# Half a layer's recurrence prepared in another order: gate products, bias split and state scan moved

## The edit

Four things are done. (1) In `cfc_pe`, a step's 48 products with h are put in another order: ahead of the wait for the second half of h stand 18 of them in place of 24; the 12 others that finish the first half's gates come right behind it, and the remaining 18 last. (2) `bias_dve` is cut in seven pieces, one behind each of the steps 8 to 14. (3) The wait for GpSimd's copy of h stands at the head of a step, no longer ahead of each write of h. (4) The decay weights come from one exponential with scale and bias, of which only the first 128 columns are masked; their product with `Bsb`, the scan and the layout run over 1920 tokens, ahead of the evacuation of the last group's second half, once GpSimd has normalised group 15; `pick` and the two additions into `Wh` come after GpSimd's work on group 16; projection and keeping of group 15 come four slots earlier.

```diff
 def project_out(g, h):
-                pe.wait_ge(ob_split, 4)
+                pe.wait_ge(ob_split, 6)
 ...
-                if k == 18 and ph == 1 and j >= 3:
+                if k == (14 if j == nt + 1 else 18) and ph == 1 and j >= 3:
                     project_b(2 * (j - 3) + 1)
 ...
-                    act.wait_ge(ssm, 3)
-                    act.activation(wt[:], wt[:], AF.Exp).then_inc(exp_done, 1)
+                    act.wait_ge(ssm, 4)
+                    act.activation(wt[:], wt[:], AF.Exp, bias=ecol[:], scale=lna[:]).then_inc(exp_done, 1)
 ...
                 if k == 11 and ph == 1 and j == nt + 1:
-                    ssm_weights()
+                    ssm_first()
 ...
-    CUT = 2048
+    CUT = 1920
     def ssm_begin():
         dve.wait_ge(round_done, 8 * NT1)
         dve.wait_ge(wp_done, 8)
+        dve.tensor_scalar(ecol[:], tofs[:], lna[:], LN1E8, ALU.mult, ALU.add).then_inc(ssm, 1)
 ...
-        dve.tensor_scalar(st_[:, 0:WLEN], wt[:], tofs[:], 0.0, ALU.add, ALU.is_ge).then_inc(ssm, 1)
-        dve.wait_ge(ssm, 1)
-        dve.tensor_scalar(wt[:], wt[:], tofs[:], lna[:], ALU.add, ALU.mult).then_inc(ssm, 1)
-        dve.wait_ge(ssm, 2)
-        dve.tensor_scalar(wt[:], wt[:], LN1E8, 0.0, ALU.add, ALU.min).then_inc(ssm, 1)
+        dve.tensor_scalar(st_[:, 0:P], wt[:, 0:P], tofs[:], 0.0, ALU.add, ALU.is_ge).then_inc(ssm, 1)
+        dve.tensor_scalar(fcol[:], tofs[:], -1.0, None, ALU.mult).then_inc(ssm, 1)
+        dve.wait_ge(ssm, 3)
+        dve.tensor_scalar(wt[:, 0:P], wt[:, 0:P], fcol[:], None, ALU.max).then_inc(ssm, 1)
 ...
+    def ssm_first():
+        dve.wait_ge(exp_done, 1)
+        dve.wait_ge(ssm, 4)
+        dve.scalar_tensor_tensor(wt[:, 0:P], wt[:, 0:P], 1.0, st_[:, 0:P], ALU.min, ALU.mult).then_inc(ssm, 1)
+        dve.wait_ge(xn_done, 16)
+        dve.wait_ge(ssm, 5)
+        dve.wait_ge(bsb_done, 15)
+        dve.scalar_tensor_tensor(wt[:, 0:CUT], wt[:, 0:CUT], 1.0, Bsb[:, 0:CUT], ALU.min, ALU.mult).then_inc(ssm, 1)
+        dve.wait_ge(ssm, 6)
+        dve.tensor_tensor_scan(st_[:, 0:CUT], acol[:].to_broadcast([P, CUT]), wt[:, 0:CUT], carry[:], ALU.mult, ALU.add).then_inc(ssm, 1)
+        dve.wait_ge(ssm, 7)
+        dve.tensor_copy(sJ[:, :, 0:CC], st_[:, 126 - CL:126 - CL + CL * CC].rearrange('p (c k) -> p k c', k=CL))
+
+    def ssm_dve():
+        dve.wait_ge(bias_mm, 1)
 ...
+        dve.wait_ge(xn_done, 17)
         dve.tensor_tensor(pick[:], ...)
 ...
         dve.scalar_tensor_tensor(Wh[:, 0:2, 1024:1536], taS[:, 0:2, :], 0.1, tbS0[:], ALU.mult, ALU.add)
         dve.scalar_tensor_tensor(Wh[:, 2:4, 1024:1536], taS[:, 2:4, :], 0.1, tbS1[:], ALU.mult, ALU.add)
-    def ssm_weights():
-        dve.wait_ge(exp_done, 1)
-        dve.tensor_tensor(wt[:], wt[:], st_[:, 0:WLEN], ALU.mult).then_inc(ssm, 1)
 ...
 def cfc_pe():
             if s:
                 pe.wait_ge(h_done, 2 * (s - 1) + 1)
-                for i, (half, kind) in enumerate(parts):
-                    for at_, c0, r in slots(half, kind):
+                early = slots(1, 0)[:ENTER]        # ENTER = 3
+                for half, kind, ks in ((0, 0, 0), (0, 1, 0), (1, 0, 0), (0, 0, 2), (0, 1, 2), (1, 0, 0), (1, 1, 0), (1, 0, 2), (1, 1, 2)):
+                    i = 2 * half + kind
+                    if (half, kind, ks) == (0, 0, 2):
+                        pe.wait_ge(h_done, 2 * (s - 1) + 2)
+                        early = [z for z in slots(1, 0) if z not in early]
+                    for at_, c0, r in early if (half, kind, ks) == (1, 0, 0) else slots(half, kind):
                         o = gb[i][:, CN * at_:CN * at_ + CN]
-                        for kk in range(2):
-                            pe.matmul(o, Wh[:, kk, c0:c0 + P], h_in[:, kk, :], start=False, stop=False, skip_group_check=True)
-                pe.wait_ge(h_done, 2 * (s - 1) + 2)
-                ...                                 # the same loop for kk 2 and 3
+                        for kk in (ks, ks + 1):
                             mm = pe.matmul(o, Wh[:, kk, c0:c0 + P], h_in[:, kk, :], start=False, stop=kk == 3, skip_group_check=True)
 ...
 def cfc_dve():
         for s in range(NSTEP):
-            if s == 1:
-                bias_dve()
+            if s >= CW + 2:
+                dve.wait_ge(hc_done, s - CW - 1)
 ...
-                if s >= CW + 2:
-                    dve.wait_ge(hc_done, s - CW - 1)
 ...
+            if 8 <= s < 15:
+                bias_dve(s - 8)
+    def bias_dve(n):                    # the same four operations, in seven calls
+        hi, lo = ob32[0:1, :], ob32[32:33, :]
+        if n < 2:
+            dve.memset(obhl[:, 512 * n:512 * n + 512], 0.0).then_inc(ob_split, 1)
+        elif n == 2:
+            dve.wait_ge(ob_split, 2)
+            dve.wait_ge(ob_in, 32)
+            dve.tensor_copy(obhl[0:1, :], hi)
 ...
```

More of the change, by code:

```diff
@@ L210, in build_nc @@
     tofs = small('tofs', 1)
+    ecol = small('ecol', 1)
+    fcol = small('fcol', 1)
     carry = small('carry', 1)
@@ L997, in ffn_act @@
                     round_x(2 * j + 4)
-                if k == 19 and ph == 1 and 3 <= j and 2 * (j - 3) + 1 < 17:
+                if k == (15 if j == nt + 1 else 19) and ph == 1 and 3 <= j and 2 * (j - 3) + 1 < 17:
                     keep_b(2 * (j - 3) + 1)
@@ L1437, in ssm_begin @@
         dve.wait_ge(iota_done, 1)
-        dve.tensor_scalar(st_[:, 0:WLEN], wt[:], tofs[:], 0.0, ALU.add, ALU.is_ge).then_inc(ssm, 1)
-        dve.wait_ge(ssm, 1)
-        dve.tensor_scalar(wt[:], wt[:], tofs[:], lna[:], ALU.add, ALU.mult).then_inc(ssm, 1)
-        dve.wait_ge(ssm, 2)
-        dve.tensor_scalar(wt[:], wt[:], LN1E8, 0.0, ALU.add, ALU.min).then_inc(ssm, 1)
+        dve.tensor_scalar(st_[:, 0:P], wt[:, 0:P], tofs[:], 0.0, ALU.add, ALU.is_ge).then_inc(ssm, 1)
+        dve.tensor_scalar(fcol[:], tofs[:], -1.0, None, ALU.mult).then_inc(ssm, 1)
+        dve.wait_ge(ssm, 3)
+        dve.tensor_scalar(wt[:, 0:P], wt[:, 0:P], fcol[:], None, ALU.max).then_inc(ssm, 1)
+        dve.memset(st_[:, WLEN:WLEN + 16], 0.0)
         dve.wait_ge(bias_in, 2)
@@ L1445, in ssm_begin @@
         dve.tensor_copy(bpad[:, 32:44], bcr[:, 0:12]).then_inc(bias_in, 1)
+    def ssm_first():
[12 more added lines that the diff above has]
+        dve.wait_ge(bias_mm, 1)
+        dve.tensor_copy(bT[:], pM[:, 0:P]).then_inc(bias_rows, 1)
+        dve.wait_ge(bias_rows, 1)
+        dve.tensor_tensor(bT[32:44, :], pM[32:44, 0:P], bT[32:44, :], ALU.subtract).then_inc(bias_rows, 1)
+        dve.tensor_scalar(tofs[:], tofs[:], 2048.0, None, ALU.add)
+        dve.wait_ge(xn_done, 17)
         dve.tensor_tensor(pick[:], idb[:, 0:12].unsqueeze(2).to_broadcast([P, 12, CN]),
@@ L1452, in ssm_begin @@
         dve.scalar_tensor_tensor(Wh[:, 2:4, 1024:1536], taS[:, 2:4, :], 0.1, tbS1[:], ALU.mult, ALU.add)
-    def ssm_weights():
-        dve.wait_ge(exp_done, 1)
-        dve.tensor_tensor(wt[:], wt[:], st_[:, 0:WLEN], ALU.mult).then_inc(ssm, 1)
[L1458 to L1472, removed]
         dve.wait_ge(whx_in, 16)
         dve.wait_ge(bsb_done, 17)
-        dve.tensor_tensor(wt[:, CUT:WLEN], wt[:, CUT:WLEN], Bsb[:, CUT:WLEN], ALU.mult).then_inc(ssm, 1)
-        dve.wait_ge(ssm, 7)
+        dve.scalar_tensor_tensor(wt[:, CUT:WLEN], wt[:, CUT:WLEN], 1.0, Bsb[:, CUT:WLEN], ALU.min, ALU.mult).then_inc(ssm, 1)
+        dve.wait_ge(ssm, 8)
         dve.tensor_tensor_scan(st_[:, CUT:WLEN], acol[:].to_broadcast([P, WLEN - CUT]), wt[:, CUT:WLEN], st_[:, CUT - 1:CUT],
                                ALU.mult, ALU.add).then_inc(ssm, 1)
-        dve.wait_ge(ssm, 8)
+        dve.wait_ge(ssm, 9)
         dve.tensor_copy(sJ[:, :, CC:SJC], st_[:, 126 - CL + CL * CC:126 - CL + CL * SJC].rearrange('p (c k) -> p k c', k=CL))
+        dve.tensor_copy(carry[:], st_[:, 2047:2048])
     NSTEP = CW + CL
+    ENTER = 3
     def cfc_pool():
@@ L1520, in cfc_pe @@
                 pe.wait_ge(h_done, 2 * (s - 1) + 1)
-                for i, (half, kind) in enumerate(parts):
-                    for at_, c0, r in slots(half, kind):
-                        o = gb[i][:, CN * at_:CN * at_ + CN]
-                        for kk in range(2):
-                            pe.matmul(o, Wh[:, kk, c0:c0 + P], h_in[:, kk, :], start=False, stop=False, skip_group_check=True)
-                pe.wait_ge(h_done, 2 * (s - 1) + 2)
[L1527 to L1530, removed]
+                early = slots(1, 0)[:ENTER]
[5 more added lines that the diff above has]
+                    for at_, c0, r in early if (half, kind, ks) == (1, 0, 0) else slots(half, kind):
+                        o = gb[i][:, CN * at_:CN * at_ + CN]
+                        for kk in (ks, ks + 1):
                             mm = pe.matmul(o, Wh[:, kk, c0:c0 + P], h_in[:, kk, :], start=False, stop=kk == 3, skip_group_check=True)
-                    mm.then_inc(gate_mm, 1)
+                    if ks == 2:
+                        mm.then_inc(gate_mm, 1)
     def cfc_act():
@@ L1567, in cfc_dve @@
```

(11 more changed lines are left out.)

## The computation

```python
x = x + 0.5 * ffn(layernorm(x))
x = x + attn(layernorm(x))
x = x + 0.5 * ffn(layernorm(x))

def attn(x):                       # B, S, D, N, H = 4, 4096, 1024, 128, 512
    xn = layernorm(x) * norm_g + norm_b
    A = sigmoid(A_log)             # N values
    B_all = xn @ B_w.T + B_b
    A_pow = A ** arange(S)
    states = A_pow * cumsum(B_all / maximum(A_pow, 1e-8))
    ssm_out = states @ C_w.T + C_b
    def step(h, xt):
        cat = [xt, h]
        ff1, ff2 = tanh(cat @ ff1_w.T + ff1_b), tanh(cat @ ff2_w.T + ff2_b)
        t = sigmoid((cat @ ta_w.T + ta_b) * 0.1 + (cat @ tb_w.T + tb_b))
        h = ff1 * (1 - t) + t * ff2
        return h, h
    cfc = scan(step, 0, ssm_out)
    return x + cfc @ out_w.T + out_b
```

## Baseline

| what | value |
|---|---|
| time, median of 3 runs | 1511.35 us (1509.9 to 1513.4) |
| profiled execution: its own time, and its span | 1509.47 us, 1507.9 us (core 1, the slowest) |
| spans of the 8 cores | 1499.4 to 1507.9 us |
| busy share PE / DVE / ACT / POOL | 81% / 72% / 59% / 45% |
| state scan of the first 2048 tokens (line 1466) | starts 726.4, 4.47 us |
| last operation ahead of the barrier (line 1480) | starts 742.3, 0.32 us |
| first product of the recurrence (line 1515) | starts 744.1 |
| step 1's first gates (line 1541) | start 749.88, 0.46 us |
| last h of the recurrence (line 1567) | starts 914.5, 0.34 us |

### Its profile

One profiled execution on the slowest core, in us unless ns is written; L12 is line 12 of the kernel. 1 busy time (PEld: TensorE's weight loads), 2 busy tenths in 40 slices (PEclk: granted clock), 3 DMA queues, 4 the chain that ended last, 5 costly groups with the idle time before them and its releaser, 6 DMA issues. The chain is left out here.

```text
span 1507.9 us, 31872 instructions; the slowest of 8 cores (1499.4 to 1507.9 us)
## 1 busy us (share of the span) xinstructions
PE 1218.9 (81%) x10370; PEld 829.0 (55%) x10370; DVE 1083.7 (72%) x2120; ACT 895.3 (59%) x1334; POOL 675.5 (45%) x658
## 2 busy tenths in 40 slices
PE   1155654999999999999368884767899999998998
PEld 0033432666666666664257772555566666665644
DVE  4698987888888888774445556687787787877741
ACT  2477767778787786762123332566676767765641
POOL 1210242578677675577500444026463454633531
PEclk9985755999999999999779997899999999999999
DMA  8846353222221201224210002011011211111011
GB/s 277 298 156 228 119 191 130 36 72 71 57 57 67 75 29 43 57 58 140 78 36 3 3 3 83 17 43 70 16 71 72 85 63 51 57 50 36 29 57 56
DMA packets 40682, 118.35 MB, mean 78 GB/s; under 512 B 4388, under 2 KB 12740, under 8 KB 40520
## 3 DMA queue, kind: packets, MB, share of 16 engines
q1 hardware_dynamic: 29144, 107.10, 20.8%
q0 software_dynamic: 11376, 9.22, 3.9%
HBM read 97.17 MB, written 25.70 MB: 81 GB/s over the span
## 5 line engine op out<-in xcount | busy, mean ns | idle before, releaser
L790 PE MATMUL bank<-xqT,w1q 128*128 128x258 bf16 (+1 forms) x4352 | 591.2, 283 | 101.2 <-DVE y L1123 84.7
L790 PEld LDWEIGHTS bank<-xqT,w1q 128*128 128x128 fp8e4 x4352 | 428.2, 102 | 267.9 <-issue 128.6
L810 PE MATMUL bank<-w2q,q 128*128 128x512 fp8e4 x2112 | 528.5, 380 | 0.0
L1350 POOL TENSOR_TENSOR y<-y,Rb 128x1024 f32<-128x1024 f32 (+1 forms) x136 | 339.4, 2520 | 203.4 <-ACT Rb L995 203.4
L1181 DVE SCALAR_TENSOR_TENSOR y<-bank,convws,y 128x256 f32<-128x256 f32 (+1 forms) x544 | 255.7, 470 | 176.2 <-ACT y L959 175.0
L959 ACT ACTIVATE y<-bank,convbs,convws 128x256 f32<-128x256 f32 (+1 forms) x544 | 295.4, 552 | 146.5 <-PE bank L790 143.7
L810 PEld LDWEIGHTS bank<-w2q,q 128*128 128x128 f16 x2112 | 204.6, 98 | 163.0 <-issue 4.0
L1123 DVE SCALAR_TENSOR_TENSOR y<-bank,convws,y 128x256 f32<-128x256 f32 (+1 forms) x544 | 253.3, 466 | 0.0
L896 ACT ACTIVATE y<-y 128x1024 f32<-128x1024 f32 (+1 forms) x136 | 140.1, 1030 | 121.3 <-DVE y L1123 120.0
L1064 DVE TENSOR_TENSOR M<-M,ab 128x1024 f32<-128x1024 f32 (+1 forms) x119 | 197.4, 1658 | 1.9 <-ACT ab L908 1.9
L918 ACT ACTIVATE q<-y 128x1024 f16<-128x1024 f32 (+1 forms) x136 | 138.9, 1023 | 22.5 <-POOL y L1350 14.3
(11 more groups left out here) (189 smaller groups left out, 1300.2 us busy)
## 6 DMA issues: line engine op xcount, KB each, us to landing
w2r<-w2T SPq DMA_DIRECT2D x28, 1024.0 KB, 6.5
w1r<-w1T SPq DMA_DIRECT2D x7, 2048.0 KB, 24.6
x1t<-xall SPq DMA_DIRECT2D x19, 512.0 KB, 3.6
basebuf<-x1t SPq DMA_DIRECT2D x17, 512.0 KB, 2.9
xg<-xall SPq DMA_DIRECT2D x16, 512.0 KB, 4.3
x1t<-x2buf SPq DMA_DIRECT2D x16, 512.0 KB, 3.5
out<-x1t SPq DMA_DIRECT2D x16, 512.0 KB, 2.7
xg<-basebuf SPq DMA_DIRECT2D x14, 512.0 KB, 4.3
```

The costliest lines, as they stand in the source:

```text
L790: mm = pe.matmul(a_bank(n)[:, 0:tw + 2], w1q[:, c, k * P:(k + 1) * P], xqT[j % 3][:, c, 0:tw + 2], start=c == 0, stop=c == DC - 1)
L810: mm = pe.matmul(pB[e % 2][:], q[:, qs, kh, :], w2q[:, kh, 512 * h:512 * h + 512], start=kh == 0, stop=kh == HC - 1)
L1350: pool.tensor_tensor(v, v, Rb[:, 0:w].unsqueeze(1).to_broadcast([P, 4, w]), ALU.mult).then_inc(scaled_done, 1)
```

## Measured

Faster: a run takes 1.5% less time than it did.

| | before | after |
|---|---|---|
| median time, us | 1511.35 (1509.9 to 1513.4) | 1487.43 (1486.95 to 1489.45, undisturbed runs) |
| ratio to before, 95% interval | | 0.985 (0.9838 to 0.9863) |
| slowest core's span in the profile, us | 1507.9 (core 1) | 1485.9 (core 2) |
| core 1's span, us | 1507.9 | 1484.1 |

The change makes the kernel 23.9 us faster. One of the five runs after (1543.55 us) had one die at a lower clock and is left out.

The account below looks back on a forecast made before the run. The prediction took everything from the last group's evacuation to the recurrence's end as one chain. Gains of 14 + 1.2 + 3.1 + 8.5 = 26.8 us, taken as 26 for some loss where another core ends last, gave 1485 us, range 1479 to 1492.

Parts of the forecast that it names:

- The bias load: Start of the recurrence, step 1: VectorE's idle wait for the bias load goes, 14 us, plus 1.2 us of slow steps.
- The other 1.2 us: Steps 2 and 3 took 4.5 and 4.0 us after TensorE cooled to clock 0.50; 1.2 us gained.
- The wait for GpSimd's copy: Recurrence: the wait costs 0.14 us a step; at the step's head it hides in idle time, 22 steps, 3.1 us.
- The stage ahead of the barrier: Group 16: GpSimd's eight small operations fall from 11.5 to 2.9 us as VectorE's operations move ahead; gain 8.5 us.
- The order of products: Recurrence steps: the new order gives nothing, since VectorE sets the second half's start either way.
- The largest fear: Recurrence: six more products come onto the chain, 0.28 us a step in 40 steps, 11 us; slower overall had chance 0.03.

Follow-up runs that it names:

- all six kernels: Kernel before 1511.35 us, after 1487.43; before with bias split alone 1496.59; after with old product order 1488.46, copy wait put back 1490.68, `pick` and `Wh` additions moved 1486.06.

## Review

### Why the prediction came out right

The forecast was 1485 us, 26 us less than before; it took 1487.4, 23.9 us less. The main cause was named rightly, one part was forecast too large by 3.4 us, and the total came nearer than the parts do: they were forecast at 26.8 us and measured at 22.6, and another 1.2 us fell in stretches where nothing was changed. That last piece is luck.

**The bias load: 14 + 1.2 us forecast.** This is the main cause of the result. The kernel before let VectorE split the output bias at step 1, and it stood idle for 10.76 us until the load had landed. With the split in seven pieces at steps 8 to 14, and nothing else of the change, the kernel took 1496.6 us against 1510.5, so 13.9 of the 23.9 us come from here. Step 1 fell from 17.71 to 3.63 us behind step 0 on core 1, 14.1 us, as the forecast had it. The pieces hide: the longest lasts 0.68 us and VectorE's idle time in a step is 1.28 us. The bias loads themselves landed as late as before: two of 4 KB, which GpSimd issues at 745.28 and 745.81 right behind one of 1 MB (`ow`, 16.1 us), took 14.2 to 15.1 us before and 14.0 to 14.7 after. Issuing them ahead of that one might have done as well; it was not tried.

The other 1.2 us were forecast for two slow steps behind the wait, run at a granted clock of 0.50. That was half right. On core 1 the granted clock is now 1.00 from 744 to 758 us, so in steps 1 to 3 it no longer falls. But step 3 now runs while the load burst is on the way, and PE stands still inside it: steps 2 and 3 of core 1 took 8.49 us before and 7.86 after, 0.6 us gained. Core 2 took 3.63, 3.63, 5.25 and 4.33 us for steps 1 to 4, 2.3 us above four even ones, and it is the slowest core of this execution. That it would have been faster without the pause is likely and was not tested.

**The wait for GpSimd's copy: 3.1 us forecast.** Right in mechanism, a little large. With the wait put back ahead of each write of h, the late steps took 3.77 us again, against 3.63, and the last 21 steps 2.3 us more. The size was off because two of those steps are longer (3.81 and 4.00 us) once the wait is gone, for a reason that stays open. From the kernel before to the kernel after the same 21 steps lost 3.4 us (80.2 to 76.9), as three of them took 4.1 us before; step 7 (4.00 in place of 3.63) and the last step's second half give 0.6 us of that back.

**The stage ahead of the barrier: 8.5 us forecast, 5.1 measured on core 1 (5.0 to 7.1 if each core is compared with itself).** This term was mis-sized. The mechanism was as stated: POOL's small operations on the last group (nine; the forecast counted eight) fell from 11.5 to 3.55 us once VectorE's product, scan and layout ran ahead of them. SBUF — State Buffer, a page of the Trainium skill, says in "SBUF: two separate sides" that GpSimd shares one port pair with a VectorE operation that has two SBUF inputs or runs in a 2-port mode, an exclusive lock held for a whole instruction. The trace agrees: one 128x2 operation of POOL took 4.64 us beside the scan, which has two inputs and took 4.47, and 0.71 beside nothing. Four things ate the rest:

- the last evacuation began at 722.51, where 721.2 was expected in this run's time (721.8 less the 0.6 us by which the run came earlier), 1.3 us: the masking of the first 128 columns stood ahead of the product, from 712.36 to 713.62, and the sum had no term for it
- POOL's chain took 3.55 and not 2.9 us, 0.6 us: one of its operations takes 0.71 us and not 0.19 even beside nothing
- product, scan and layout of the last 256 columns, with the copy of the carry behind them, take 1.92 us from first start to last end where 128 columns took 1.30, 0.6 us
- `pick` and the additions into `Wh`, moved behind POOL's `xn`, lie beside its write of `x1t`, which grew from 1.19 to 4.34 us; the barrier waits for the store of that tile. With the three operations moved off it, the distance to the first step fell on all cores, by 1.2 us on most (0.9 to 1.6)

That is 3.7 us against the 3.4 that were missing (8.5 less 5.1); the forecast's own pieces, 8.6 for POOL and 0.2 for the evacuation (721.8 where it had been 722.0), give 8.8, which closes the gap. The last item was the miss that a look at the diff could have avoided: work was taken from beside one chain of POOL and part of it put beside another.

**The order of products: nothing forecast.** Right. With the old order put back the kernel took 1488.5 us, and the steps at the full clock stayed at 3.63 us: the second half of h comes from VectorE 1.13 us behind the first, and 24 products take 1.10, so in either order it is VectorE that sets the start of the second set. It is a near thing in the old order, by 0.03 us. The largest fear, 11 us for six products that come later, did not come true: the distance did not grow by their 0.28 us.

The parts add up on core 1: 14.1 us (step 1), 0.6 (steps 2 and 3), 2.8 (the other 37 steps and the last step's second half, mostly the copy wait), 5.1 (stage), and the 1.2 in stretches with the same code: 23.8 us.

### What to carry to other kernels

In a chain of small steps, look first for the one step that is not like the others: a single wait for a late load gave more than all the other changes together (13.9 of 23.9 us), and work that isn't needed yet can be moved behind it at no cost where each piece fits in the idle time of a step. A wait ahead of the last operation of a chain costs although its condition was met long ago; at the head of the step, where the engine is idle anyway, it cost nothing here. When VectorE's work is moved, ask for every place what GpSimd does there, and what waits for that.

### What the runs showed of the hardware

**PE stood still in the middle of a set of products, with nothing to wait for, while the load burst was on.** PE's and DVE's timeline of the kernel after, core 2:

```profile
751.48 0.71 PE L1539 MATMUL bank<-hcur,Wh 128*128 128x86 bf16 x14 [0.23 <-DVE hcur L1574]
...
752.13 0.34 DVE L1574 SCALAR_TENSOR_TENSOR hcur<-mixu,gateF 128x172 bf16<-128x172 f32 x1
754.00 0.19 PEld L1539 LDWEIGHTS bank<-hcur,Wh 128*128 128x128 bf16 x4 [1.95 <-issue]
754.00 0.29 PE L1539 MATMUL bank<-hcur,Wh 128*128 128x86 bf16 x3 [1.81 <-issue]
```

14 products of step 3 ran, 4 more had their input, and PE issued nothing for 1.81 us. The activity by stretch of the same core (busy us and instructions of PE, PEld, DVE, ACT, POOL; then granted clock, share of the DMA engines, GB/s):

```profile
750.00:752.00 2.00, 1.77 (x47) 1.66 (x43) 1.58 (x5) 0.88 (x4) 0.00 (x0) 1.00 1.08 261
752.00:754.00 2.00, 0.19 (x5) 0.05 (x3) 0.36 (x2) 0.00 (x0) 0.00 (x0) 1.00 1.06 253
754.00:756.00 2.00, 2.00 (x33) 2.00 (x34) 0.53 (x2) 0.66 (x2) 0.00 (x0) 0.61 0.81 152
756.00:758.00 2.00, 2.00 (x33) 2.00 (x31) 1.49 (x5) 0.66 (x2) 0.00 (x0) 0.53 0.02 4
```

The DMA engines are full, and after the pause the granted clock falls towards half, 1.2 of 2.4 GHz, so the next step is slow as well. The pause lasts 0 to 1.8 us on the cores of the kernel after and up to 3.2 us with the old order of products. In the five kernels without the wait for the bias at step 1, step 3 takes 3.8 us or more on 20 of the 40 cores. Step 1 does so on 8; its delay was not looked into.

The traces point to PE's instructions arriving late. Runtime: NRT & Kernel Launch, a page of the Trainium skill, says in "Instruction fetch mechanics" that an engine's instructions come by a DMA queue in blocks of 16 KiB. The packet records of these traces show such blocks: queue q8, of kind "instruction", moves one packet of 16384 bytes every 4.3 to 8.2 us during the recurrence, and none for 15 us while PE stood idle at step 1 of the kernel before, so it goes with PE's work. On core 2 above, one such packet ran from 751.73 to 752.65, and PE went on at 754.00, 1.35 us behind its end. The 16 pauses of over 0.6 us in step 3, on the 40 cores of the five kernels, lasted 0.71 to 3.15 us; all began 9.3 to 9.5 us behind the first `mixd` and all ended 1.3 to 1.6 us behind the end of such a packet. In the kernel before, core 1's packet (755.17 to 756.07) fell into the 14.5 us in which PE waited for the bias step, so its lateness cost nothing. That it was the load burst that held the packet up is not shown, as no run moved the burst.

**Single steps are longer at fixed places.** Step 18 began 4.30 us behind step 17 in all six kernels, on every core (4.29 to 4.30), against 3.63 around it. This one is the program's own: in step 17, the first that is kept, VectorE has one more operation for each half of h, as DVE's timeline of the kernel after, core 1, shows.

```profile
804.14 0.34 DVE L1564 TENSOR_TENSOR mixd<-gateF 128x172 f32<-128x172 f32 x1 [1.28 <-ACT gateF L1550]
...
805.47 0.23 DVE L1572 TENSOR_SCALAR hcur<-hcur,pcs 128x2 bf16<-128x2 bf16 x1
805.61 0.33 DVE L1564 TENSOR_TENSOR mixd<-gateF 128x172 f32<-128x172 f32 x1
```

The second half begins 1.47 us behind the first in place of 1.13, and twice that difference is the 0.67 us. Step 11 took 3.93 us in all six kernels too. Others shift with the code: step 7 took 4.00 us in the four kernels with the changed stage and 3.63 in the two without. The cause of these was not looked for.

**A wait that is already met is not free:** 0.07 us for each on VectorE, when it stands between two operations that follow each other.
